# A two-layer decoder on eight cores: the second convolution multiplies out of PSUM and sums on TensorE, and a one-hot table is loaded by GpSimd's DMA queue

## The chip, the cores and the metric

The kernel runs on one Trainium2 chip, on all 8 of its NeuronCores at once. The cores do not talk to each other: each takes 2 of the 16 sequences (B = 2, 128 tokens each, so 256 tokens a core). Cores 0 to 3 are one die, 4 to 7 the other. The metric is the device time in microseconds (us) of the slowest core. In the profile PE is TensorE, PEld its weight loads, DVE is VectorE, ACT is ScalarE, POOL is GpSimd, and SP (SPq in rows) is the engine that here only issues DMAs.

## The reference, cut to what matters

```python
def reference(x, fside_S2_0, ctx_2048, ...):           # x, ctx: (16, 128, 256), float32
    x = x + L0_attn(layernorm(x))                      # 16 heads, 4 key/value heads, rope, causal
    x = x + L0_xattn(layernorm(x), k=L0_xattn_k, x1=ctx, x2=ctx)   # a long convolution ("conv0")
    x = x + L0_ffn(layernorm(x))                       # 16 experts of width 176, top 6, and a shared one
    x = x + L1_attn(layernorm(x))                      # 16 heads of 16, by Fourier transform and cumsum
    x = x + L1_xattn(k=ctx, v=ctx, q=layernorm(x))     # the second convolution ("conv1")
    x = x + L1_ffn(layernorm(x))                       # 8 experts of width 256, top 2
    return x

def L1_xattn(k, v, q, ssm_kernel, D):                  # head_dim 8, so H = 16 heads of 8 channels
    kv  = einsum('bhil,bhjl->bijhl', k, v)             # 8 x 8 pairs for each head
    y   = causal_conv(kv, ssm_kernel) + kv * D         # depends on ctx alone, not on x
    out = einsum('bijhl,bhil->bjhl', y, q)             # for each j the sum over i of y[i, j] * q[i]
    return out

def L0_ffn(x):                                         # the part the one-hot table serves
    cw = weights of the 6 chosen experts for each token            # (tokens, 16)
    for e in experts:
        y += cw[:, e] * ((silu(x @ W1.T + B1) * (x @ W3.T + B3)) @ W2.T + B2)
```

In conv1 the axis that is called time (length 128) and the channels lie swapped: (16, 128, 256) is read as channels 128 by length 256. `y` is finished before conv1 begins; what is left there is the last einsum.

## The kernel before, in words

Each engine has one instruction stream, written out by hand in the order of the stages: attention 0, convolution 0, experts 0, attention 1, convolution 1, experts 1. Nothing plans the order: the stream of an engine is what the Python functions `tensor`, `scalar`, `gpsimd`, `vector` and `sync` of each stage emit, one after another, and engines meet by semaphores. `kept`, `done`, `nt_done` and the like are such semaphores. An instruction whose semaphore is not there yet holds all that stands behind it on its engine.

**Between stages** stands a layernorm (`norm_vector`, line 182). VectorE adds the stage's result from PSUM to `x` (L191), takes the statistics (L198, L202, L206), GpSimd takes the power minus one half (`norm_gpsimd`, L236), VectorE applies it and writes `xn` (L210), and TensorE turns `xn` (`norm_turned`, L243). With `together=False` the two sequences (tiles b = 0, 1) go one behind the other.

**Convolution 1** (line 1644). `ahead.y` holds the convolved pairs in SBUF, 128 x 1024 for each of the four combinations of half c and sequence b (index a = c * B + b). They were made ahead, by TensorE on the sly in earlier stages, and the last two heads by `ahead.convolve` right before the stage. In the stage, `xn` is turned into PSUM (`ps_n`), and ScalarE copies both halves of a sequence to SBUF, `nT` (L1686). Then each half goes its own way:

- half c = 0: VectorE multiplies (`times_xn`, L1667) into `z`, and TensorE sums the eight products and turns them back at once: eight 128 x 128 matmuls of `z` against the identity, accumulated in PSUM (L1679);
- half c = 1: GpSimd multiplies (`times_xn_for_sum`, L1661) into `zs`, VectorE sums it (`tensor_reduce`, L1704) into `oT`, and TensorE turns it back (L1681).

The first of VectorE's products is run inside attention 1's layernorm, ahead of the apply of sequence 1 (`meanwhile`, L225). `keep_clock` (L168) is a run of matmuls on the identity, whose result nobody reads.

**Convolution 0** (line 971). After the layernorm GpSimd makes the low part of a weight buffer (`ring.split_lo_last`, L124) and then for 16 heads the products `c_pairs` (L1041); VectorE makes one product `c_w` (L1052); TensorE multiplies `c_w` by a mask (L1004) and then convolves the 16 heads (L356 to L358), each waiting for its `c_pairs`.

**The one-hot table** `picked` (128 x 13 x 256) spreads each token's expert weights over the hidden rows in experts 0 (L1246). TensorE wants it in the rounded type float32r. SP loads it as float32 into `pick_raw` in two DMAs (L1124, L1128), and ScalarE rounds it in four pieces (`round_picks`, one in convolution 0 and three in experts 0).

## Time and profile before

| | |
|---|---|
| time, median of 3 runs | 233.29 us (232.43 to 233.83) |
| the profiled execution | 233.15 us |
| its span on the slowest core, core 6 | 230.7 us |
| spans of the eight cores | 225.2 to 230.7 us |
| PE busy | 209.8 us (91%) |
| POOL busy | 150.8 us (65%) |
| DVE busy | 166.6 us (72%) |
| ACT busy | 127.9 us (55%) |
| the chain that ended last | PE 71%, DVE 14%, POOL 5%, issue 4%, DMA 3%, ACT 2% |

The span counts from the first to the last instruction of the slowest core; the execution's own time is 2.45 us longer. The stages of core 6 lie about so: attention 0 to 68 us, convolution 0 to 89, experts 0 to 156, attention 1 to 174, convolution 1 to 190, experts 1 to the end. A share of busy time is a mean over these stages. What an edit is worth is to be read in its own stage, from which instruction waited for which.

### The profile page before, as it was taken

The page shows a single profiled execution, that of the slowest core. Times are in us where ns is not written, and L with a number is a line of the kernel's source. Part 1 is how long each engine was busy: PE and PEld are TensorE (multiplying, and loading weights), DVE is VectorE, ACT ScalarE, POOL GpSimd, SP SyncE. Part 2 cuts the span into 40 slices and gives each one's busy share as a digit, 9 for nine tenths or more (in the row PEclk, how much of TensorE's full clock was granted, in tenths as well). Part 3 has the DMA queues.
Part 4 walks back from the last instruction along what each step waited for, and adds up shares of the span by engine and source line. Part 5 has one row for each costly group of instructions (what it writes and reads, how often), then busy time and mean ns, then how long its engine had stood idle before and what let it go on. Part 6 is the DMA issues. An engine that isn't in the chain of part 4 may idle for free.

```text
span 230.7 us, 4563 instructions; the slowest of 8 cores (225.2 to 230.7 us)
## 1 busy us (share of the span) xinstructions
PE 209.8 (91%) x1533; PEld 193.1 (84%) x1533; DVE 166.6 (72%) x372; ACT 127.9 (55%) x307; POOL 150.8 (65%) x162
## 2 busy tenths in 40 slices
PE   7689979998997999998999999969979489999994
PEld 6577769998885999988999999959558389999993
DVE  2575937799647696649999989964387965568854
ACT  2547767575863454567876577671632007677631
POOL 2358987786695896968878886774008603657841
PEclk9999999999999999999999999985999979999999
DMA  4971599913920780254456446544000003053001
GB/s 115 287 257 48 165 325 304 327 36 105 342 69 5 270 330 2 83 192 139 136 179 222 147 147 217 169 159 136 0 3 0 0 0 133 6 140 136 0 4 45
DMA packets 13814, 31.03 MB, mean 134 GB/s; under 512 B 2272, under 2 KB 6752, under 8 KB 13536
## 3 DMA queue, kind: packets, MB, share of 16 engines
q1 hardware_dynamic: 13792, 30.74, 40.3%
q8 instruction: 13, 0.21, 0.4%
q14 instruction: 9, 0.07, 0.2%
HBM read 30.48 MB, written 0.26 MB: 133 GB/s over the span
## 4 chain that ended last, share of the span: by engine, by line
PE 71%; DVE 14%; POOL 5%; issue 4%; DMA 3%; ACT 2%; SPq 0%; DVEq 0%; ACTq 0%; POOLq 0%
PE bank L108 17%; PE bank L110 16%; PE bank L109 16%; PE bank L356 3%; PE bank L357 3%; PE bank L358 3%; DMA a_w_raw<-in_L_attn_W 3%; DVE c_z L1667 2%; PE bank L611 2%; POOL a_qk L790 2%; PE bank L1679 2%; DVE xn L210 2%; PE bank L601 2%; PE bank L619 1%; PE bank L1246 1%
## 5 line engine op out<-in xcount | busy, mean ns | idle before, releaser
L124 POOL TENSOR_TENSOR f_h_l<-f_h,f_h_h 128x256 fp32r<-128x256 f32 x39 | 32.2, 826 | 26.3 <-ACT f_h_h L120 26.3
L108 PE MATMUL bank<-f_xT_h,in_h 128*128 128x256 f32 (+1 forms) x164 | 46.2, 282 | 0.0
L110 PE MATMUL bank<-f_xT_h,in_l 128*128 128x256 f32 (+1 forms) x164 | 46.0, 281 | 0.0
L109 PE MATMUL bank<-f_xT_l,in_h 128*128 128x256 f32 (+1 forms) x164 | 45.9, 280 | 0.0
L124 POOL TENSOR_TENSOR in_l<-in_raw,in_h 128x512 fp32r<-128x512 f32 x26 | 34.6, 1332 | 15.1 <-DVE a_pp L1623 13.3
L108 PEld LDWEIGHTS bank<-f_xT_h,in_h 128*128 128x128 f32 (+1 forms) x164 | 30.9, 188 | 0.0
L109 PEld LDWEIGHTS bank<-f_xT_l,in_h 128*128 128x128 f32 (+1 forms) x164 | 30.8, 188 | 0.0
L110 PEld LDWEIGHTS bank<-f_xT_h,in_l 128*128 128x128 f32 (+1 forms) x164 | 30.7, 187 | 0.0
L120 ACT ACTIVATE in_h<-in_raw 128x1024 fp32r<-128x1024 f32 x21 | 22.2, 1057 | 14.2 <-PE bank L110 13.2
L108 PE MATMUL bank<-out_h,f_h_h 128*128 128x256 f32 (+1 forms) x82 | 24.0, 293 | 3.1 <-issue 1.6
L110 PE MATMUL bank<-out_h,f_h_l 128*128 128x256 f32 (+1 forms) x82 | 23.4, 285 | 0.0
L109 PE MATMUL bank<-out_l,f_h_h 128*128 128x256 f32 (+1 forms) x82 | 23.3, 284 | 0.0
L120 ACT ACTIVATE f_h_h<-f_h 128x256 fp32r<-128x256 f32 (+1 forms) x41 | 17.0, 414 | 10.6 <-DVE f_h L1435 7.0
L124 DVE TENSOR_TENSOR out_l<-out_raw,out_h 128x512 fp32r<-128x512 f32 x16 | 21.1, 1319 | 0.1
L108 PEld LDWEIGHTS bank<-out_h,f_h_h 128*128 128x128 f32 (+1 forms) x82 | 15.7, 191 | 4.2 <-issue 2.3
L124 DVE TENSOR_TENSOR in_l<-in_raw,in_h 128x512 fp32r<-128x512 f32 x16 | 11.0, 690 | 9.6 <-ACT in_h L120 9.6
L236 POOL TENSOR_TENSOR rstd<-vare,minus_half 128x1 f32<-128x1 f32 x12 | 6.5, 550 | 14.6 <-DVE vare L206 14.6
L110 PEld LDWEIGHTS bank<-out_h,f_h_l 128*128 128x128 f32 (+1 forms) x82 | 15.8, 192 | 0.0
L109 PEld LDWEIGHTS bank<-out_l,f_h_h 128*128 128x128 f32 (+1 forms) x82 | 15.7, 192 | 0.0
L790 POOL TENSOR_TENSOR a_qk<-a_rc,a_rs 128x640 f32<-128x640 f32 x7 | 11.9, 1696 | 5.5 <-DVE a_rs L880 5.5
L727 ACT ACTIVATE a_pr<-bank,a_nmax 128x128 f32<-128x128 f32 x32 | 11.3, 370 | 4.0 <-DVE a_nmax L897 3.9
L422 POOL TENSOR_TENSOR ahead_y<-ctxT_sb 128x256 f32<-128x256 f32 x16 | 13.2, 835 | 0.0
(208 smaller groups left out, 616.8 us busy)
## 6 DMA issues: line engine op xcount, KB each, us to landing
in_raw<-in_L_in SPq DMA_DIRECT2D x21, 512.0 KB, 3.5
out_raw<-in_L_out SPq DMA_DIRECT2D x21, 256.0 KB, 3.9
taps_sb<-in_taps SPq DMA_DIRECT2D x2, 2048.0 KB, 12.6
a_wo_raw<-in_L_attn_Wo SPq DMA_DIRECT2D x4, 512.0 KB, 7.4
a_w_raw<-in_L_attn_W SPq DMA_DIRECT2D x4, 384.0 KB, 7.3
a_w_raw<-in_L_attn_W SPq DMA_DIRECT2D x2, 768.0 KB, 5.3
pick_raw<-in_pick SPq DMA_DIRECT2D x1, 896.0 KB, 7.5
pick_raw<-in_pick SPq DMA_DIRECT2D x1, 768.0 KB, 10.0
```

Of the source, the lines that this page charges most:

```text
L108: pe.matmul(out, lh, rh, start=start, stop=False, **more)
L109: pe.matmul(out, lh, rl, start=False, stop=False, **more)
L110: return pe.matmul(out, ll, rh, start=False, stop=stop, **more)
L120: return act.activation(dst, src, ACT.Copy)
L124: return eng.tensor_tensor(dst, src, hi.bitcast(F32), ALU.subtract)
L236: pool.tensor_tensor(self.rstd[:, b:b + 1], self.vare[:, b:b + 1], self.minus_half[:, 0:1], ALU.pow).then_inc(self.rstd_done, 1)
L356: pe.matmul(out[:, 0:half], near, pairs(0), start=True, stop=True)
L357: pe.matmul(out[:, half:2 * half], far, pairs(0), start=True, stop=False)
L358: return pe.matmul(out[:, half:2 * half], near, pairs(1), start=False, stop=True)
L422: pool.tensor_tensor(self.y[:, :, h * CW:(h + 1) * CW, :], by_first(of_head), by_second(of_head), ALU.mult).then_inc(self.pairs_made, 1)
L727: last = act.activation(pr[:, m % 2, h, :], ps_s[m % 2][:, h * S:(h + 1) * S], ACT.Exp, bias=nmax[:, m % 2, h:h + 1], accum_out=rsum[:, m ...
L790: pool.tensor_tensor(qk[:, :], rc[:, :], rs[:, :], ALU.add).then_inc(roped, 1)
```

## The change

Three things are done.

1. Convolution 1. All four combinations of half and sequence are now multiplied by `times_xn` and summed on TensorE. VectorE does three of them and reads the turned `xn` straight from PSUM; GpSimd does one, (c, b) = (1, 0), from a 128 x 128 copy in SBUF that ScalarE makes for it alone. GpSimd now waits until both sequences' `xn` are written. The reductions on VectorE, `zs`, `oT` and the turning back of `oT` are gone. The filler matmuls go from 11 to 3.
2. Attention 1's layernorm no longer has a product inside it; all products come behind it.
3. The table goes by one DMA from GpSimd's queue, `load_picks`, from float32 in memory to float32r in `picked`. It is issued ahead of `ring.split_lo_last` in convolution 0. The two DMAs on SP, `pick_raw` and ScalarE's four roundings are gone, and so are TensorE's waits for pieces; one wait for the whole table stands ahead of its first use.

```diff
@@ norm_vector
-            if meanwhile:
-                meanwhile()
             apply(1)
@@ convolution0
         ring.load(sp, 3)
-        expert_consts.load_late_picks(sp)
 ...
         expert_consts.split_hi(act)
-        expert_consts.round_picks(act, 0)
 ...
     def gpsimd(pool):
         core.norm_gpsimd(pool, 1)
         pool.wait_ge(core.xn_done, 2 * B)
+        expert_consts.load_picks(pool)
         ring.split_lo_last(pool, 0)
@@ ExpertConstants
-        cut = self.PIECES[0]
-        sp.dma_start(self.pick_raw[:, 0:cut, :], dram["pick0"][:, 0:cut, :]).then_inc(self.early_picks, 16)
+    def load_picks(self, pool):
+        pool.dma_start(self.picked[:, :, :], self.core.dram["pick0"]).then_inc(self.picks_loaded, 16)
@@ experts
         def unit_weights(slot, c, R, n):
-            consts.pick_ready(pe, slot)
 ...
             pe.wait_ge(sig.cellT_done, 1)
+            pe.wait_ge(consts.picks_loaded, 16)
 ...
-            if cfg.biased and c == 0 and 1 <= slot < len(consts.PIECES):
-                consts.round_picks(act, slot)
@@ convolution1
+    ON_GPSIMD = (1, 0)
+    ON_VECTOR = ((0, 0), (0, 1), (1, 1))
+
+    def times_xn(eng, c, b, turned):
+        shape, a = [P, CH, CW, CW], c * B + b
         return eng.tensor_tensor(z[:, a, :, :].rearrange("p i (h j) -> p h i j", j=CW),
                                  ahead.y[:, a, :, :].rearrange("p (h i) j -> p h i j", i=CW),
-                                 nT[:, a, :].rearrange("p (h i) -> p h i", i=CW).unsqueeze(3).to_broadcast(shape), ALU.mult)
+                                 turned.rearrange("p (h i) -> p h i", i=CW).unsqueeze(3).to_broadcast(shape), ALU.mult)
 
     def tensor(pe):
         for b in range(B):
             core.norm_turned(pe, phase, b, lambda c: ps_n[b][:, c * P:(c + 1) * P]).then_inc(nt_done, 1)
-            if b == 0:
-                core.keep_clock(pe, bank[6], 11)
+        core.keep_clock(pe, bank[6], 3)
         for b in range(B):
-            pe.wait_ge(z_done, b + 1)
-            for i in range(CW):
-                pe.matmul(ps_o[b][:, 0:P], z[:, b, i, :], ident[:, :], start=i == 0, stop=i == CW - 1)
-            pe.wait_ge(o_done, b + 1)
-            pe.transpose(ps_o[b][:, P:2 * P], oT[:, B + b, :], ident[:, :]).then_inc(back_done, 1)
+            for c in range(DC):
+                if (c, b) == ON_GPSIMD:
+                    pe.wait_ge(z_pool, 1)
+                else:
+                    pe.wait_ge(z_done, 1 + ON_VECTOR.index((c, b)))
+                for i in range(CW):
+                    last = pe.matmul(ps_o[b][:, c * P:(c + 1) * P], z[:, c * B + b, i, :], ident[:, :], start=i == 0,
+                                     stop=i == CW - 1)
+            last.then_inc(back_done, 1)
 
     def scalar(act):
 ...
+        c, b = ON_GPSIMD
+        act.wait_ge(nt_done, b + 1)
+        act.activation(nT[:, :], ps_n[b][:, c * P:(c + 1) * P], ACT.Copy).then_inc(nT_done, 1)
 
     def gpsimd(pool):
+        c, b = ON_GPSIMD
         core.norm_gpsimd(pool, phase)
         pool.wait_ge(ahead.kept, Ahead.HEAD0 + CH)
 ...
+        pool.wait_ge(nT_done, 1)
+        pool.wait_ge(core.xn_done, (phase + 1) * B)
+        times_xn(pool, c, b, nT[:, :]).then_inc(z_pool, 1)
 
+    def vector(dve):
         dve.wait_ge(ahead.kept, Ahead.HEAD0 + CH)
+        dve.wait_ge(nT_done, 1)
+        for c, b in ON_VECTOR:
+            dve.wait_ge(nt_done, b + 1)
+            times_xn(dve, c, b, ps_n[b][:, c * P:(c + 1) * P]).then_inc(z_done, 1)
```

Three places show how the streams change. A row is one instruction: its line, operation, out<-in, the shape, and in brackets the semaphores it waits for; the line numbers of the two kernels differ a little. The first place is GpSimd at the start of convolution 0, of the kernel before and then of the changed one. `xn` is the normed input, `in_l` the low part of a weight buffer, `c_pairs` the products for the heads.

```order
L236 TENSOR_TENSOR rstd<-vare,minus_half 128x1 [waits var_done] x2
L124 TENSOR_TENSOR in_l<-in_raw,in_h 128x512 [waits ring_in_hi,xn_done]
L1041 TENSOR_TENSOR c_pairs<-c_nT,ctxT_sb 128x256 [waits c0_nT_done]
L1041 TENSOR_TENSOR c_pairs<-c_nT,ctxT_sb 128x256 x2
L1041 TENSOR_TENSOR c_pairs<-c_nT,ctxT_sb 128x256 [waits c0_conv_done] x13
```

The same place of the changed kernel:

```order
L234 TENSOR_TENSOR rstd<-vare,minus_half 128x1 [waits var_done] x2
L1118 DMA picked<-in_pick 128x3328 [waits xn_done]
L124 TENSOR_TENSOR in_l<-in_raw,in_h 128x512 [waits ring_in_hi]
L1038 TENSOR_TENSOR c_pairs<-c_nT,ctxT_sb 128x256 [waits c0_nT_done]
L1038 TENSOR_TENSOR c_pairs<-c_nT,ctxT_sb 128x256 x2
```

The DMA has come in between the norm and all of GpSimd's work for the convolution.

The second place is VectorE from the last statistics of attention 1 into convolution 1, before. `bank` is PSUM, `c_z` and `c_zs` are the products, `c_oT` the reduced sums.

```order
L206 TENSOR_SCALAR vare<-mv 128x1 [waits dve_step]
L1667 TENSOR_TENSOR c_z<-ahead_y,c_nT 128x16x8x8 [waits c1_nT_done,ahead_kept]
L210 TENSOR_SCALAR xn<-x,mv,rstd 128x256 [waits rstd_done]
L1704 TENSOR_REDUCE c_oT<-c_zs 128x128 [waits c1_z_pool]
L1667 TENSOR_TENSOR c_z<-ahead_y,c_nT 128x16x8x8 [waits c1_nT_done,ahead_kept]
L191 TENSOR_TENSOR x<-x,bank 128x256 [waits c1_back_done]
L1704 TENSOR_REDUCE c_oT<-c_zs 128x128 [waits c1_z_pool]
```

And of the changed kernel:

```order
L206 TENSOR_SCALAR vare<-mv 128x1 [waits dve_step]
L210 TENSOR_SCALAR xn<-x,mv,rstd 128x256 [waits rstd_done]
L1640 TENSOR_TENSOR c_z<-ahead_y,bank 128x16x8x8 [waits c1_nt_done,c1_nT_done,ahead_kept]
L1640 TENSOR_TENSOR c_z<-ahead_y,bank 128x16x8x8 [waits c1_nt_done] x2
L191 TENSOR_TENSOR x<-x,bank 128x256 [waits c1_back_done]
```

The apply of `xn` stands first, three products follow, and the two reductions are gone.

The third place is TensorE in convolution 1, before:

```order
L243 MATMUL bank<-ident_sb,xn 128x128
L168 MATMUL bank<-ident_sb 128x128 x11
L243 MATMUL bank<-ident_sb,xn 128x128 [waits xn_done]
L243 MATMUL bank<-ident_sb,xn 128x128
L1679 MATMUL bank<-ident_sb,c_z 128x128 [waits c1_z_done]
L1679 MATMUL bank<-ident_sb,c_z 128x128 x7
L1681 MATMUL bank<-ident_sb,c_oT 128x128 [waits c1_o_done]
L1679 MATMUL bank<-ident_sb,c_z 128x128 [waits c1_z_done]
L1679 MATMUL bank<-ident_sb,c_z 128x128 x7
L1681 MATMUL bank<-ident_sb,c_oT 128x128 [waits c1_o_done]
```

And of the changed kernel:

```order
L241 MATMUL bank<-ident_sb,xn 128x128 [waits xn_done]
L241 MATMUL bank<-ident_sb,xn 128x128
L168 MATMUL bank<-ident_sb 128x128 x3
L1655 MATMUL bank<-ident_sb,c_z 128x128 [waits c1_z_done]
L1655 MATMUL bank<-ident_sb,c_z 128x128 x7
L1655 MATMUL bank<-ident_sb,c_z 128x128 [waits c1_z_pool]
L1655 MATMUL bank<-ident_sb,c_z 128x128 x7
L1655 MATMUL bank<-ident_sb,c_z 128x128 [waits c1_z_done]
L1655 MATMUL bank<-ident_sb,c_z 128x128 x7
L1655 MATMUL bank<-ident_sb,c_z 128x128 [waits c1_z_done]
L1655 MATMUL bank<-ident_sb,c_z 128x128 x7
```

Two groups of eight and two turned sums have become four groups of eight, one of which waits for GpSimd.

## Rows read from the trace of the kernel before

**Rows 1.** Span and granted clock of two cores

```profile
core 1: 226.0 us, clock 1.000
core 6: 230.7 us, clock 0.978
```

**Rows 2.** Chain of core 6 that ended last (start us, us, what), in convolution 1

```profile
178.21 2.36 DVE xn L210
```

**Rows 3.** Timeline of core 6, convolution 1 (start us, us, engine, line, out<-in)

```profile
175.56 0.41 DVE L210 TENSOR_SCALAR xn<-x,mv,rstd 128x256 f32<-128x256 f32 x1
...
176.33 0.55 POOL L236 TENSOR_TENSOR rstd<-vare,minus_half 128x1 f32<-128x1 f32 x1 [0.81 <-DVE vare L206]
...
176.99 1.23 DVE L1667 TENSOR_TENSOR c_z<-ahead_y,c_nT 128x1024 f32<-128x1024 f32 x1 [0.74 <-ACT c_nT L1686]
177.03 3.39 POOL L1661 TENSOR_TENSOR c_zs<-ahead_y,c_nT 128x1024 f32<-128x1024 f32 x1
178.13 2.44 DVE L210 TENSOR_SCALAR xn<-x,mv,rstd 128x256 f32<-128x256 f32 x1
...
180.90 1.95 PE L1679 MATMUL bank<-ident_sb,c_z 128*128 128x128 f32 x16
...
181.56 2.35 POOL L1661 TENSOR_TENSOR c_zs<-ahead_y,c_nT 128x1024 f32<-128x1024 f32 x1 [1.14 <-ACT c_nT L1686]
181.62 3.37 DVE L1667 TENSOR_TENSOR c_z<-ahead_y,c_nT 128x1024 f32<-128x1024 f32 x1
...
182.69 0.27 PE L1681 MATMUL bank<-ident_sb,c_oT 128*128 128x128 f32 x1
...
185.04 3.63 PE L1679 MATMUL bank<-ident_sb,c_z 128*128 128x128 f32 x16 [2.08 <-DVE c_z L1667]
...
188.51 0.27 PE L1681 MATMUL bank<-ident_sb,c_oT 128*128 128x128 f32 x1
...
188.82 0.42 DVE L191 TENSOR_TENSOR x<-x,bank 128x256 f32<-128x256 f32 x1 [1.63 <-PE bank L1681]
```

**Rows 4.** Timeline of core 1, the same product and the same last add

```profile
173.93 1.23 DVE L1667 TENSOR_TENSOR c_z<-ahead_y,c_nT 128x1024 f32<-128x1024 f32 x1 [0.74 <-ACT c_nT L1686]
...
184.18 0.42 DVE L191 TENSOR_TENSOR x<-x,bank 128x256 f32<-128x256 f32 x1
```

**Rows 5.** Window of core 6: length, busy of PE, PEld, DVE, ACT, POOL, then PEclk

```profile
186.00:188.00 2.00, 2.00 (x12) 2.00 (x11) 1.11 (x4) 0.00 (x0) 0.55 (x1) 0.50 0.00 0
```

**Rows 6.** Timeline of core 6, start of convolution 0

```profile
72.91 1.27 POOL L124 TENSOR_TENSOR in_l<-in_raw,in_h 128x512 fp32r<-128x512 f32 x1 [0.53 <-DVE xn L210]
72.93 1.79 DVE L1052 SCALAR_TENSOR_TENSOR c_w<-xn,skip,ctok 128x512 f32<-128x512 f32 x1
...
73.11 0.43 SPq L1124 DMA_DIRECT2D pick_raw<-in_pick  x1
73.16 1.03 PE L434 MATMUL bank<-fold_raw 128*128 128x256 f32 x4
...
74.87 1.10 PE L1004 MATMUL bank<-c_w,same_head_sb 128*128 128x512 f32 x2 [0.68 <-DVE c_w L1052]
...
75.80 0.39 PE L356 MATMUL bank<-c_pairs,taps_sb 128*128 128x128 f32 x2
```

**Rows 7.** Groups by line (out<-in xcount | busy, mean ns | idle before)

```profile
L1058 DVE TENSOR_TENSOR c_z<-bank,ctxT_sb 128x256 f32<-128x256 f32 x16 | 6.8, 424 | 2.2 <-PE bank L358 2.2
```

**Rows 8.** Convolution 0's pairs by line: ns min/median/max, first and last start

```profile
L1041 POOL TENSOR_TENSOR c_pairs<-c_nT,ctxT_sb x16: 619/625/1071, 74.1 to 84.8; 128x256 f32<-128x256 f32 x16
```

**Rows 9.** The table: first use, its second load (KB, us to landing), its roundings

```profile
100.02 0.40 PE L1246 MATMUL bank<-f_cellT,picked 128*128 128x256 f32 x2
...
pick_raw<-in_pick SPq DMA_DIRECT2D x1, 768.0 KB, 10.0
...
L120 ACT ACTIVATE picked<-pick_raw x4: 614/617/1699, 80.7 to 114.0; 128x512 fp32r<-128x512 f32 x3, 128x1792 fp32r<-128x1792 f32 x1
```

**Rows 10.** Waits of PE in experts 0, 88 to 150 us (in total, times, longest)

```profile
PE bank L108 <- issue: 0.6, 1, 0.6
```

More of the change, by code:

```diff
@@ L180, in step, with norm_vector @@
         return self.dve_steps
-    def norm_vector(self, dve, k, tile_sum=None, ready=None, together=True, between=None, meanwhile=None):
+    def norm_vector(self, dve, k, tile_sum=None, ready=None, together=True, between=None):
         done = [0] * B
@@ L1102, in __init__ @@
         self.r_both = [core.sbuf(ctx, f"r_both{k}", [P, DC, 2 * cfg.experts], F32R) for k, cfg in enumerate(layers)]
-        (self.loaded, self.early_picks, self.late_picks, self.hi_done, self.lo_done, self.picks_hi, self.cell_cleared,
-         self.cell_set) = core.sems("consts_", "loaded early_picks late_picks hi_done lo_done picks_hi cell_cleared cell_set")
-    def add_scratch(self, ctx):
-        self.pick_raw = self.core.sbuf(ctx, "pick_raw", [P, Layer0.slots, HIDDEN])
+        self.loaded, self.picks_loaded, self.hi_done, self.lo_done, self.cell_cleared, self.cell_set = core.sems(
+            "consts_", "loaded picks_loaded hi_done lo_done cell_cleared cell_set")
     def clear_cell(self, pool):
@@ L1122, in load @@
             sp.dma_start(dst, src).then_inc(self.loaded, 16)
-        cut = self.PIECES[0]
-        sp.dma_start(self.pick_raw[:, 0:cut, :], dram["pick0"][:, 0:cut, :]).then_inc(self.early_picks, 16)
-    def load_late_picks(self, sp):
-        cut = self.PIECES[0]
-        sp.dma_start(self.pick_raw[:, cut:, :], self.core.dram["pick0"][:, cut:, :]).then_inc(self.late_picks, 16)
-    def round_picks(self, act, piece):
-        lo, hi = ((0,) + self.PIECES)[piece:piece + 2]
-        act.wait_ge(self.early_picks if piece == 0 else self.late_picks, 16)
-        copy_hi(act, self.picked[:, lo:hi, :], self.pick_raw[:, lo:hi, :]).then_inc(self.picks_hi, 1)
-    def pick_ready(self, pe, slot):
-        pe.wait_ge(self.picks_hi, 1 + sum(slot >= cut for cut in self.PIECES[:-1]))
+    def load_picks(self, pool):
+        pool.dma_start(self.picked[:, :, :], self.core.dram["pick0"]).then_inc(self.picks_loaded, 16)
     def split_hi(self, act):
@@ L1586, in gpsimd @@
         ring.split_lo_alone(pool, Layer0.slots + 2)
-    def vector(dve, meanwhile):
+    def vector(dve):
         def invert(b):
@@ L1636, in vector @@
         core.norm_vector(dve, phase + 1, lambda b: ps_o[b][:, 0:D], lambda b: dve.wait_ge(out_done, b + 1),
-                         together=False, meanwhile=meanwhile)
+                         together=False)
     stage = Stage(tensor, scalar, gpsimd, vector)
@@ L1683, in scalar @@
     def scalar(act):
-        for b in range(B):
-            act.wait_ge(nt_done, b + 1)
-            act.activation(nT[:, b::B, :], ps_n[b][:, 0:D].rearrange("p (c s) -> p c s", c=DC),
-                           ACT.Copy).then_inc(nT_done, 1)
+        c, b = ON_GPSIMD
+        act.wait_ge(nt_done, b + 1)
+        act.activation(nT[:, :], ps_n[b][:, c * P:(c + 1) * P], ACT.Copy).then_inc(nT_done, 1)
     def gpsimd(pool):
+        c, b = ON_GPSIMD
         core.norm_gpsimd(pool, phase)
         pool.wait_ge(ahead.kept, Ahead.HEAD0 + CH)
-        for b in range(B):
-            pool.wait_ge(nT_done, b + 1)
-            times_xn_for_sum(pool, b).then_inc(z_pool, 1)
@@ L1708, in vector @@
         core.norm_vector(dve, phase + 1, lambda b: ps_o[b][:, 0:D], lambda b: dve.wait_ge(back_done, b + 1),
-                         together=False, between=lambda: second_half(1))
-    stage = Stage(tensor, scalar, gpsimd, vector)
-    stage.first_half = first_half
-    return stage
+                         together=False)
+    return Stage(tensor, scalar, gpsimd, vector)
 EARLY_SKIPS = 6
@@ L1739, in build @@
         consts = ExpertConstants(core, stack)
-        with ExitStack() as while_picks_load:
-            consts.add_scratch(while_picks_load)
-            with ExitStack() as ctx:
-                c0 = convolution0(core, early, ctx, ring, consts)
-            with ExitStack() as ctx:
-                f0 = experts(core, ctx, ring, consts, sig, ahead, Layer0)
+        with ExitStack() as ctx:
+            c0 = convolution0(core, early, ctx, ring, consts)
+        with ExitStack() as ctx:
+            f0 = experts(core, ctx, ring, consts, sig, ahead, Layer0)
         with ExitStack() as ctx:
```

28 lines of the change are left out of this document (5 added, 23 removed).

## The prediction

> **What bounds the kernel now.** I read the spans of the cores first: core 6 is the slowest, and its TensorE was not always granted the full clock, while core 1's was, and is 4.7 us shorter [rows 1]. So the metric is core 6's, and a saving counts there. The chain that ended last is TensorE for 71% of the span, but in convolution 1 it runs over VectorE: its one apply of `xn` stands there with 2.36 us [rows 2]. The timeline shows why [rows 3]. The product at 176.99 took VectorE 1.23 us. GpSimd's product of the same size, begun 0.04 us later, took 3.39, where the second took 2.35. VectorE's apply took 2.44 us and ended within 0.2 us of GpSimd's product. In the second round GpSimd began first, and VectorE's product took 3.37 us in place of 1.23. So two such instructions, each reading SBUF, do not run together here: the later one waits for the earlier. VectorE's products that read PSUM, in convolution 0, ran at 0.42 us for 256 elements beside a GpSimd that was always at work [rows 7, 8]. TensorE meanwhile stands idle; after 2.08 us of it, its second group of sums took 3.63 us, where the first took 1.95, at a granted clock of 0.50, the 1.2 GHz level in place of 2.4 [rows 3, 5].
>
> In convolution 0 the start is a race of two chains towards TensorE's first head at 75.80 [rows 6]: `c_w`, the mask matmul, the head; and GpSimd's `in_l`, the first `c_pairs`, the head.
>
> **Convolution 1, worked out for core 6.** GpSimd's second power ends at 176.88. The apply takes 0.41 us with no GpSimd product beside it, as sequence 0's did at 175.56 [rows 3], and there is none now, since GpSimd waits for it: 176.92 to 177.33. VectorE's three products follow. Each reads one operand from PSUM, so I take 1.23 us alone, 1.13 from start to start: the first ends at 178.48, the second at 179.61, the third at 180.74. GpSimd starts at 177.42 and needs 2.35: 179.77.
>
> TensorE's cost is a group of eight sums at 1.79 us (180.90 to 182.69, at the full clock) and there are now four in place of two. Its turning of sequence 1 and three filler matmuls end near 178.35, inside the first product. So the sums run 178.53 to 180.32, 182.11, 183.90 and 185.69. Only the first group waits: GpSimd's product is there 0.55 us before its group's turn, VectorE's others earlier still. That is the cover for the slower GpSimd, and it is thin.
>
> The add of sequence 1 began 0.31 us after the last TensorE instruction ahead of it began (188.51 to 188.82). Here that instruction begins near 185.58, so the add starts at 185.89 in place of 188.82: **2.93 us earlier on core 6**. Sequence 0's add falls at 182.4 and its norm is done by 185, so it is out of the way. What is late next is TensorE itself, 7.2 us of unbroken sums; moving more from the other engines to it would cost.
>
> A core that kept its clock gains less. On core 1 the add stood 10.25 us behind the first product's start [rows 4]; by the sum it would stand 8.90 behind that point: 1.35 us. The difference, 1.58, is the low clock's price, 3.63 less 1.79, less what the reduction hid.
>
> **The table's new path.** What leaves: two DMA issues on SP at 0.43 us, four roundings on ScalarE, 1.70 and three of 0.61 [rows 6, 9], and TensorE's piece waits. None is on the path: TensorE waited in experts 0 only 0.6 us for its own issue [rows 10]. I cost all that at 0. If ScalarE's cover went, it would be up to 3.5 us of roundings, but those are what is taken away. The data: issued near 73 and first used at 100.02, so it has 27 us; half of it took 10.0 by SP's queue [rows 9]. Cost 0 there, too, also for the two ring loads behind it on SP, which are issued earlier and share the same total of bytes.
>
> What comes: one DMA on GpSimd's queue ahead of `in_l` and of all 16 `c_pairs`. Call the time that GpSimd is held X. Before, `c_w` waited for `in_l`: it took 1.79 us and ended 0.54 after `in_l` did. With nothing to wait for it ends near 73.5. The fold matmuls hold TensorE until 74.05 or so; then the mask matmul, 0.93 from start to the head, gives a head at 74.98 [rows 6]. GpSimd's chain: 72.91 + X, 1.2 for `in_l` (the first pair began at 74.1), 0.62 for a pair [rows 8] and some 0.12 to TensorE: a head at 74.85 + X. The later of the two counts, against 75.80. So the edit costs X - 0.95, and no less than -0.82. The first 0.95 us of X are free because `c_w` no longer stands behind `in_l`. A pair takes 0.62 us and they began 0.71 apart (16 starts, 74.1 to 84.8), so TensorE sets the pace after the first and nothing piles up.
>
> X has no row. Below, SP's issue of a like load took 0.43; above, a GpSimd that touched 13 x 256 elements at the pace of `in_l` (1.22 from its start to the next for 512) would take 7.9. I take 1.27, a whole GpSimd instruction as its neighbour, since it is nearest in place and engine, and the issue touches addresses and not elements. Cost: +0.32; with 0.43 it is -0.52.
>
> The Trainium skill, "DMA: Bandwidth & Descriptors", section on latency and other measured facts, puts the first byte of a DMA from GpSimd's queue at about 1 us, for the software that writes the descriptors. No row here shows it. By an estimate from that page X is 1.0 and the cost 0.05, so the time would be 0.27 us below mine.
>
> **The sum.** 233.15 for the profiled execution, less 2.93, plus 0.32: 230.54, so **230.5 us**. The median was 233.29, 0.14 above this execution, which is less than I can resolve.
>
> **The rivals.**
>
> *The slowest core is one that had kept its clock.* Which core falls to the low level differs: core 1 did not. If the core that sets the metric was not held by the low clock in this stage, the gain is 1.35: 233.15 - 1.35 + 0.32 = 232.1. For: the runs spread over 1.4 us, about that price. Against: the slowest core shows the loss.
>
> *The clock falls during the sums.* One stretch at the low level adds 1.84 (3.63 less 1.79): 232.4. Against: TensorE's idle time in front of them shrinks to some 0.9 us, and the fall was seen behind 2.08 us of idle time.
>
> *GpSimd's product is slower in its new form.* It writes in runs of eight with steps between, not one flat row of 1024. If it takes twice 2.35, it is 1.8 us past its turn: 232.3. Against: `c_pairs`, with a repeated operand, ran at the same pace per element as `in_l` [rows 6, 8].
>
> *VectorE holds up GpSimd's DMA.* Rows 3 show the hold in both directions. `c_w` begins at 72.93, just when the DMA is being issued, and might hold it for its own 0.54 to 0.7 us: 231.2. The Trainium skill, "SBUF — State Buffer", section "SBUF: two separate sides", warns of this for a VectorE instruction in a two-port mode. `c_w` reads two tensors, and by the same page a descriptor write needs the other interface, so by that rule the time stays where it was.
>
> *Slower than before: GpSimd is held long.* One mechanism, in front of `in_l` at 72.9: the DMA is spelled out by GpSimd in software, with a change of type on the way. Every us of X above 0.95 moves convolution 0 and all after it. The gain of 2.93 is used up at X = 3.88, and from 5.05 the kernel is slower by more than 0.5%. At 7.9, the upper bound, the cost is 6.98: 237.2. For it: no GpSimd DMA stands anywhere in this trace, and nothing covers its first pairs. Against: the like issue on SP took 0.43 us for half the table [rows 6].
>
> **How the numbers follow.** Forecast 0.58; the other slowest core 0.14; low clock 0.06; slow product 0.06; held DMA 0.05; held GpSimd 0.11. About 0.5% (1.17 us) is what a measurement of this kernel tells from no change, so faster means below 232.1. That takes the forecast, the held DMA, half of the second case and a third of the next two: 0.74. Within 0.5%: 0.15. Slower: 0.11. The range goes down to 229.5 (X at 0.43 gives 229.7, and a little for a clock kept elsewhere) and up to 232.6, past the three cases near 232.3; it leaves out the long hold.
>
> **What would show it.** Right: apply of `xn` in convolution 1 at 0.4 us; three products at 1.2 us beside a GpSimd product of 2.4; 32 sums without a gap at 0.11 us a pass and PEclk 1.00 there; the last add some 9 us behind the apply's start. In convolution 0, `c_w` near 0.6 us and the first head near 76.1. Wrong: products above 2 us (PSUM does not free VectorE), TensorE waiting for GpSimd's product before the second group, `in_l` starting more than 2 us behind the second apply, or TensorE waiting for the table at the end of the router in experts 0. The forecast falls with any of these, and also if the slowest core's low clock in the stage was not what made it slowest.

## The result, and the profile after

The changed kernel took 231.16 us in the median of 22 runs, the kernel before 232.74 in 22 runs beside it: ratio 0.9899, 95% interval 0.9866 to 0.9931. In a second series of 12 runs against 35 the ratio was 0.9955 (0.9919 to 0.9992). Both intervals lie below 1. They put the gain at 2.4 and at 1.0 us, and each value lies outside the other's interval, so the size is known only as "between 1 and 2.5 us". The forecast was 230.5, in a range of 229.5 to 232.6.

The stages tell more than the whole. I measure a stage from the start of its first apply of `xn` to the start of the next stage's, on each of the eight cores, because everything else waits for these (core 6 of the kernel before: 71.07, 90.89, 158.71, 175.56, 189.62). Where I name a core at full clock, it is one whose TensorE was at 2.4 GHz through that stage. In some executions, of several kernels, a group of cores is granted less clock in experts 1 as well and takes 44.7 to 44.9 us there in place of 41.1, so small edits are judged by their stage, medians count every execution, and ratios and mean core spans leave out those in the slower state. The rows below are from the profiled execution of the second series, 230.63 us.

| stage | before | after |
|---|---|---|
| start to convolution 0 | 68.9 to 71.4 | 69.6 to 72.3 |
| convolution 0 | 19.82 on all | 19.99 on all |
| experts 0 | 67.1 to 67.8 | 67.1 to 67.9 |
| attention 1 | 14.82 at full clock, up to 16.88 | 14.82, up to 16.90 |
| convolution 1 | 12.48 on five cores, 13.40 on one, 14.07 on two | 11.20 on all |
| experts 1 to the end | 41.0 to 41.3 | 41.0 to 41.2 |

The page of the slowest core, busy time and DMA queues (packets, MB, share of 16 engines):

```profile
span 228.3 us, 4558 instructions; the slowest of 8 cores (223.8 to 228.3 us)
...
PE 209.7 (92%) x1547; PEld 192.8 (84%) x1547; DVE 160.5 (70%) x371; ACT 124.5 (55%) x302; POOL 147.4 (65%) x162
...
q0 software_dynamic: 144, 1.70, 2.0%
```

VectorE has lost 6 us, ScalarE and GpSimd some 3 each, and TensorE, the bound, nothing. The queue q0 is the table, now issued by GpSimd.

Convolution 1 in the timeline of core 2 (start us, us, engine, line, out<-in), against [rows 3]:

```profile
174.25 0.41 DVE L210 TENSOR_SCALAR xn<-x,mv,rstd 128x256 f32<-128x256 f32 x1
...
175.61 0.41 DVE L210 TENSOR_SCALAR xn<-x,mv,rstd 128x256 f32<-128x256 f32 x1 [0.67 <-POOL rstd L234]
175.94 3.48 DVE L1640 TENSOR_TENSOR c_z<-ahead_y,bank 128x1024 f32<-128x1024 f32 x3
...
176.19 1.97 POOL L1640 TENSOR_TENSOR c_z<-ahead_y,c_nT 128x1024 f32<-128x1024 f32 x1 [0.62 <-DVE xn L210]
...
177.21 7.41 PE L1655 MATMUL bank<-ident_sb,c_z 128*128 128x128 f32 x64
181.08 0.42 DVE L191 TENSOR_TENSOR x<-x,bank 128x256 f32<-128x256 f32 x1 [1.67 <-PE bank L1655]
...
184.66 0.42 DVE L191 TENSOR_TENSOR x<-x,bank 128x256 f32<-128x256 f32 x1 [2.29 <-PE bank L1655]
...
185.46 0.40 DVE L210 TENSOR_SCALAR xn<-x,mv,rstd 128x256 f32<-128x256 f32 x1
```

The second apply takes 0.41 us where it took 2.44. The three products take 1.16 each beside GpSimd's, which takes 1.97. The 32 sums (64 rows, two to each) stand without a gap for 7.41 us, and the last add begins 9.05 us behind the apply.

The start of convolution 0 on the same core, against [rows 6]:

```profile
70.92 0.41 DVE L210 TENSOR_SCALAR xn<-x,mv,rstd 128x256 f32<-128x256 f32 x1 [0.67 <-POOL rstd L234]
...
71.44 0.75 DVE L1049 SCALAR_TENSOR_TENSOR c_w<-xn,skip,ctok 128x512 f32<-128x512 f32 x1
...
71.64 0.73 POOL L1118 DMA_DIRECT2D picked<-in_pick  x1 [0.76 <-DVE xn L210]
...
72.39 1.28 POOL L124 TENSOR_TENSOR in_l<-in_raw,in_h 128x512 fp32r<-128x512 f32 x1
72.53 1.02 PE L1001 MATMUL bank<-c_w,same_head_sb 128*128 128x512 f32 x2
...
73.62 2.39 POOL L1038 TENSOR_TENSOR c_pairs<-c_nT,ctxT_sb 128x256 f32<-128x256 f32 x4
...
74.39 0.46 PE L354 MATMUL bank<-c_pairs,taps_sb 128*128 128x128 f32 x2 [0.84 <-POOL c_pairs L1038]
74.69 0.39 PE L355 MATMUL bank<-c_pairs,taps_sb 128*128 128x128 f32 x2
```

`c_w` runs at 0.75 us in place of 1.79, as it no longer stands behind `in_l`. The issue takes 0.73 us, and TensorE waits 0.84 us for the first pair: GpSimd's chain is now the later one.

### The profile page after: what moved, and what is told of

It reads as the page before. It is cut to its first block, busy times and chain, and to the rows that moved or that the text cites. A ratio compares the mean times of both kernels' runs of the same rounds, so it can differ in the third digit from the quotient of the medians.

```text
span 229.8 us, 4558 instructions; the slowest of 8 cores (223.4 to 229.8 us)
## 1 busy us (share of the span) xinstructions
PE 214.1 (93%) x1547; PEld 197.6 (86%) x1547; DVE 160.5 (70%) x371; ACT 124.6 (54%) x302; POOL 147.2 (64%) x162
## 4 chain that ended last, share of the span: by engine, by line
PE 75%; DVE 10%; POOL 6%; issue 3%; DMA 3%; ACT 2%; SPq 1%; DVEq 0%; ACTq 0%; POOLq 0%
PE bank L108 18%; PE bank L110 16%; PE bank L109 16%; PE bank L1655 3%; PE bank L354 3%; PE bank L356 3%; PE bank L355 3%; DMA a_w_raw<-in_L_attn_W 3%; PE bank L609 2%; POOL a_qk L788 2%; PE bank L599 2%; PE bank L617 1%; PE bank L1227 1%; DVE a_rc L875 1%; PE bank L432 1%
## 5 line engine op out<-in xcount | busy, mean ns | idle before, releaser
L108 PE MATMUL bank<-f_xT_h,in_h 128*128 128x256 f32 (+1 forms) x164 | 47.4, 289 | 0.0
L110 PE MATMUL bank<-f_xT_h,in_l 128*128 128x256 f32 (+1 forms) x164 | 47.2, 288 | 0.0
L109 PE MATMUL bank<-f_xT_l,in_h 128*128 128x256 f32 (+1 forms) x164 | 47.1, 287 | 0.0
L108 PEld LDWEIGHTS bank<-f_xT_h,in_h 128*128 128x128 f32 (+1 forms) x164 | 32.4, 198 | 0.0
L109 PEld LDWEIGHTS bank<-f_xT_l,in_h 128*128 128x128 f32 (+1 forms) x164 | 32.3, 197 | 0.0
L110 PEld LDWEIGHTS bank<-f_xT_h,in_l 128*128 128x128 f32 (+1 forms) x164 | 32.3, 197 | 0.0
L108 PE MATMUL bank<-out_h,f_h_h 128*128 128x256 f32 (+1 forms) x82 | 24.9, 304 | 2.6 <-issue 1.4
L120 ACT ACTIVATE f_h_h<-f_h 128x256 fp32r<-128x256 f32 (+1 forms) x41 | 17.0, 414 | 10.8 <-DVE f_h L1415 7.6
L108 PEld LDWEIGHTS bank<-out_h,f_h_h 128*128 128x128 f32 (+1 forms) x82 | 16.7, 203 | 3.8 <-issue 2.1
L110 PEld LDWEIGHTS bank<-out_h,f_h_l 128*128 128x128 f32 (+1 forms) x82 | 16.9, 206 | 0.0
L109 PEld LDWEIGHTS bank<-out_l,f_h_h 128*128 128x128 f32 (+1 forms) x82 | 16.9, 206 | 0.0
```

The costliest lines, as they stand in the source:

```text
L108: pe.matmul(out, lh, rh, start=start, stop=False, **more)
L109: pe.matmul(out, lh, rl, start=False, stop=False, **more)
L110: return pe.matmul(out, ll, rh, start=False, stop=stop, **more)
L120: return act.activation(dst, src, ACT.Copy)
```

## The experiments

Kernels of one group ran beside their own runs of the kernel before. The second convolution's stage and the first's were read on all eight cores of each profile.

**1. The changed kernel once more.** No edit.

> The changed kernel, once more, to read its stages where no die is disturbed. By my theory convolution 1 (first apply of xn to the first apply of the next stage) takes 11.2 us on every core, whatever its clock was before, and convolution 0 takes 19.99. If the gain hung on a lucky clock, some core would show 12 us or more in convolution 1. Time 230.5 to 231.5.

Convolution 1 took 11.20 or 11.21 us on all eight cores, convolution 0 19.99 to 20.00; the median was 231.03. Its slowest core, core 3, started late (72.31) and lost 1.21 us in attention 1; neither stage was touched by the change.

**2. and 3. Each part alone.** The first has only the diff's parts on the table, the second only those on convolution 1 and its layernorm.

> The kernel before with the table's new path alone. Theory (the table costs what the first head loses, and nothing else): convolution 0 takes 19.99 in place of 19.82, convolution 1 stays at 12.48 on cores at full clock and about 14.07 on those held by the low clock, experts 0 unchanged at 67.1; the time is 0.2 us above the kernel before. Rival (the freed ScalarE and SP time, or a quieter start, is a gain of its own): attention, experts 0 or convolution 0 is shorter and the time is below the kernel before by 0.5 us or more.

> The kernel before with the second convolution's change alone. Theory: convolution 1 takes 11.2 us on every core, convolution 0 stays at 19.82; the time is 1.3 to 2.9 us below the kernel before and 0.2 below the changed kernel. Rival (the two parts help each other): the gain is clearly less than that of the whole change.

| | convolution 0 | convolution 1 | median | ratio (95%) | mean core span |
|---|---|---|---|---|---|
| before | 19.82 | 12.48 to 14.07 | 231.96 | | 227.21 |
| whole change | 19.99 | 11.20 | 231.03 | 0.9955 (0.9919 to 0.9992) | 225.93 |
| table alone | 19.99 | 12.47 to 13.38 | 231.69 | 1.0020 (0.9984 to 1.0055) | 227.51 |
| convolution 1 alone | 19.82 | 11.21 | 230.22 | 0.9942 (0.9909 to 0.9974) | 225.64 |

The parts don't touch each other. The table's path costs 0.17 us in its stage and buys nothing elsewhere; the convolution brings 1.28 us where the clock was full. The last column is the mean span of all cores in the runs compared. It falls by 1.57 us for the convolution alone, 1.28 and some 0.3 that fits the cores that had lost clock, rises by 0.30 for the table alone, and falls by 1.28 for both. On the four cores that lost clock in convolution 1 with the table alone, the stage took 13.1 to 13.4 us and not the 14.07 that I had put down.

**4. The low clock apart.** The kernel before, with TensorE kept busy in the gaps of convolution 1:

```diff
             if b == 0:
-                core.keep_clock(pe, bank[6], 11)
+                core.keep_clock(pe, bank[6], 17)
 ...
             pe.transpose(ps_o[b][:, P:2 * P], oT[:, B + b, :], ident[:, :]).then_inc(back_done, 1)
+            if b == 0:
+                core.keep_clock(pe, bank[6], 9)
```

> The kernel before with more filler matmuls in convolution 1: 17 in place of 11 ahead of the first sums, and 9 more between the two groups of sums, so that TensorE stands idle less there. Nothing else is changed. It separates two parts of the gain. Theory: the price of the low clock (14.07 less 12.48, 1.59 us, on the cores that fall to it) comes from TensorE's idle time in this stage, so the stage takes about 12.5 us on all cores here and the slowest core gains at most 1.6 us; the rest (1.28) belongs to the products and the reduction, and stays lost. Rival (the clock falls for another reason, busy neighbours or the stage ahead): cores at 14 us are still there, and nothing is gained. If the fillers come in the way of the sums, the stage is longer than 12.5 on all cores.

Timeline of its core 4, TensorE:

```profile
181.58 0.27 PE L1681 MATMUL bank<-ident_sb,c_oT 128*128 128x128 f32 x1
181.69 2.17 PE L168 MATMUL bank<-ident_sb 128*128 128x128 f32 x18
183.94 2.05 PE L1679 MATMUL bank<-ident_sb,c_z 128*128 128x128 f32 x16
```

In [rows 3] TensorE stood idle for 2.08 us here and the sums then took 3.63 us; with the gap filled they take 2.05. The stage took 12.48 to 12.50 us on all eight cores, with this one among them, though it had lost clock in attention 1 (16.73 us). In the two profiles with the old convolution and the old fillers, 7 of 16 cores took 13.1 to 14.07. So the fall belongs to TensorE's gaps in this stage, and the fillers cost the stage nothing. But the time did not follow: ratio 0.9989 (0.9950 to 1.0028), mean core span 227.10 against 227.21. The 16 cores lost 7.1 us together, 0.44 us per core, and an edit worth that is within this interval. Had the slowest core lost 1.59 us here in every execution, the ratio would be near 0.993, outside the interval. The low clock's 1.59 us is real on a core that has it, and small in the metric.

**5. and 6. What frees VectorE.** First all of VectorE's products take ScalarE's copy in SBUF, in the changed kernel; ScalarE copies both halves of both sequences for it (lines not shown):

```diff
 ...
         for c, b in ON_VECTOR:
-            dve.wait_ge(nt_done, b + 1)
-            times_xn(dve, c, b, ps_n[b][:, c * P:(c + 1) * P]).then_inc(z_done, 1)
+            dve.wait_ge(nT_done, b + 1)
+            times_xn(dve, c, b, nT[:, c * B + b, :]).then_inc(z_done, 1)
```

> The changed kernel, but ScalarE copies the turned xn of both sequences to SBUF and VectorE's three products read that copy in place of PSUM. Same instructions otherwise, same sums. Theory (two products that both read SBUF do not run together on VectorE and GpSimd; the PSUM operand is what frees them): one product of VectorE or GpSimd's takes 3 us or more, TensorE waits for it, and convolution 1 takes 12.2 to 14.5 us in place of 11.20. Rival (the hold before came from the apply or the layout, not from where the operand lies): all products stay at 1.2 and 2.0 us and the stage is 11.2 to 11.6, the difference being ScalarE's copy alone.

The products by line on its core 6 (ns min/median/max, first and last start):

```profile
L1640 DVE TENSOR_TENSOR c_z<-ahead_y,c_nT x3: 1210/1218/2992, 173.3 to 177.3; 128x1024 f32<-128x1024 f32 x3
L1640 POOL TENSOR_TENSOR c_z<-ahead_y,c_nT x1: 2790/2790/2790, 173.6 to 173.6; 128x1024 f32<-128x1024 f32 x1
```

The products differ in nothing but the operand's place and the wait for its copy, and the hold is back: one product of VectorE takes 2.99 us in place of 1.16, GpSimd's 2.79 in place of 1.97. So far the theory held. Yet convolution 1 took 11.24 or 11.25 us on all cores, 0.04 more, and I had expected at least 12.2: TensorE has 7.4 us of sums to do, and the late products are still there in time. In the changed kernel the PSUM operand is worth 0.04 us of the stage.

Is it worth something where TensorE does not cover it? The kernel before, with this edit alone; the products still wait for ScalarE's copy, so nothing is ordered otherwise:

```diff
-    def times_xn(eng, a):
+    def times_xn(eng, a, turned):
 ...
-        times_xn(dve, b).then_inc(z_done, 1)
+        times_xn(dve, b, ps_n[b][:, 0:P]).then_inc(z_done, 1)
```

> The kernel before with one change: VectorE's two products of convolution 1 (L1649) read the turned xn from PSUM in place of ScalarE's copy. They still wait for that copy, so nothing is ordered otherwise; the reduction, the turn back and the table's old path stay. It splits the second convolution's change into its two halves, since the run with all products from SBUF had shown the PSUM operand to be worth 0.04 us once the sums are on TensorE. Theory (the operand frees the two engines from each other, and in the old form the hold lay on the path): the second product takes 1.2 us in place of 3.38, GpSimd's first 2.35 or less in place of 3.39, convolution 1 takes 10.0 to 11.4 us in place of 12.48 to 14.07. Rival (the gain comes from summing on TensorE alone): convolution 1 stays within 0.3 us of 12.48 where the clock is full, since the reduction and the turn still stand behind GpSimd.

Timeline of its core 0:

```profile
174.01 1.22 DVE L1667 TENSOR_TENSOR c_z<-ahead_y,bank 128x1024 f32<-128x1024 f32 x1 [0.74 <-ACT c_nT L1686]
174.05 2.35 POOL L1661 TENSOR_TENSOR c_zs<-ahead_y,c_nT 128x1024 f32<-128x1024 f32 x1
175.15 1.41 DVE L210 TENSOR_SCALAR xn<-x,mv,rstd 128x256 f32<-128x256 f32 x1
176.48 1.21 DVE L1704 TENSOR_REDUCE c_oT<-c_zs 128x128 f32<-128x1024 f32 x1
...
177.55 2.36 POOL L1661 TENSOR_TENSOR c_zs<-ahead_y,c_nT 128x1024 f32<-128x1024 f32 x1 [1.15 <-ACT c_nT L1686]
177.61 1.20 DVE L1667 TENSOR_TENSOR c_z<-ahead_y,bank 128x1024 f32<-128x1024 f32 x1
```

Row by row against [rows 3]: GpSimd's first product 2.35 us in place of 3.39, the apply 1.41 in place of 2.44, VectorE's second product 1.20 in place of 3.37. The apply still reads SBUF, and still ends just behind GpSimd's product, which ends 1.04 us earlier. Convolution 1 took 10.02 or 10.03 us on all cores. With one operand moved the stage is 1.17 us shorter than with the whole change:

| convolution 1, us | reduction and turn kept | all sums on TensorE |
|---|---|---|
| VectorE reads SBUF | 12.48 (full clock) | 11.24 |
| VectorE reads PSUM | 10.03 | 11.20 |

(The right column also has all products behind the apply, and GpSimd makes one product there, not two, in the other layout.) Either half alone shortens the stage, the sums on TensorE by 1.24 us and the operand by 2.45, and they don't add: with both it is 1.28. Once VectorE reads PSUM, the rest of the change is a loss of 1.17, and run 8 shows that it lies in the sums. In the runs the kernel with this one edit stood at 0.9933 (0.9893 to 0.9972) to the kernel before, 230.54 against 232.35 us.

**7. Is GpSimd's share needed?** All four products on VectorE, no copy on ScalarE:

```diff
-    ON_GPSIMD = (1, 0)
-    ON_VECTOR = ((0, 0), (0, 1), (1, 1))
+    ON_VECTOR = ((0, 0), (1, 0), (0, 1), (1, 1))
 ...
```

> The changed kernel with all four products on VectorE, none on GpSimd, and no copy by ScalarE. Theory (TensorE's 32 sums bound the stage, a product takes 1.16 us and its group of eight sums 1.85): convolution 1 stays within 0.1 us of 11.20 and the time is the changed kernel's. Rival (GpSimd's share is needed): the fourth product comes late, TensorE waits, the stage is 11.5 or more. Nearest bound of that: four products end 4.64 us behind their start, the fourth group is due 5.6 behind the first.

```profile
172.63 4.60 DVE L1639 TENSOR_TENSOR c_z<-ahead_y,bank 128x1024 f32<-128x1024 f32 x4
...
173.89 7.41 PE L1651 MATMUL bank<-ident_sb,c_z 128*128 128x128 f32 x64
```

This is the timeline of its core 3: four products in 4.60 us, the same 7.41 us of sums. Convolution 1 took 11.20 or 11.21 us. The ratio, from only three runs of it, was 0.9856 (0.9760 to 0.9952), too wide to rank it. GpSimd and ScalarE do nothing here that is needed.

**8. Is TensorE the bound?** The last product is summed by VectorE's reduction again, one turn on TensorE takes the place of eight sums:

```diff
-    ON_VECTOR = ((0, 0), (0, 1), (1, 1))
+    ON_VECTOR = ((0, 0), (0, 1))
+    REDUCED = (1, 1)
 ...
+                if (c, b) == REDUCED:
+                    pe.wait_ge(o_done, 1)
+                    last = pe.transpose(ps_o[b][:, c * P:(c + 1) * P], oT[:, :], ident[:, :])
+                    continue
 ...
+        times_xn_for_sum(dve, c, b, ps_n[b][:, c * P:(c + 1) * P]).then_inc(zs_done, 1)
+        dve.wait_ge(zs_done, 1)
+        dve.tensor_reduce(oT[:, :], zs[:, :, :], AX.X, ALU.add).then_inc(o_done, 1)
```

> The changed kernel with the last of the four products, (1, 1), summed by VectorE's reduction and one turn on TensorE, as before, while the other three stay on TensorE. It asks whether TensorE's 32 sums are now the bound, as my sum has it. Theory: one group of eight sums (1.85 us) leaves TensorE and a turn of 0.2 takes its place; the product and reduction end some 4.8 us behind the first product's start, before the third group's end. Convolution 1 takes 9.5 to 9.9 us in place of 11.20. Rival (the reduction reads SBUF and is held by GpSimd's product, or comes late): 10.5 us or more.

Timeline of its core 5:

```profile
176.00 5.62 PE L1669 MATMUL bank<-ident_sb,c_z 128*128 128x128 f32 x48
177.00 1.21 DVE L1643 TENSOR_TENSOR c_zs<-ahead_y,bank 128x1024 f32<-128x1024 f32 x1
178.24 1.22 DVE L1695 TENSOR_REDUCE c_oT<-c_zs 128x128 f32<-128x1024 f32 x1
...
181.46 0.27 PE L1662 MATMUL bank<-ident_sb,c_oT 128*128 128x128 f32 x1
```

The reduced sums are ready 2 us before TensorE turns them. Convolution 1 took 9.52 or 9.53 us on all cores, 1.67 less than the changed kernel. The time does not resolve it, 0.9952 (0.9893 to 1.0011) from four runs of it: on four cores of the profile experts 1 took 44.7 us or more.

**9. and 10. What the table's issue costs.** Two DMAs, of 7 and 6 slots, in place of one (TensorE waits for both):

```diff
-        pool.dma_start(self.picked[:, :, :], self.core.dram["pick0"]).then_inc(self.picks_loaded, 16)
+        for lo, hi in ((0, 7), (7, Layer0.slots)):
+            pool.dma_start(self.picked[:, lo:hi, :], self.core.dram["pick0"][:, lo:hi, :]).then_inc(self.picks_loaded, 16)
```

> The changed kernel with the table fetched by two DMAs on GpSimd's queue, of 7 and 6 of the 13 slots, in place of one. It tells what holds GpSimd. Theory (each issue has a fixed price of about 0.97 us from its start to the next instruction): in_l and the first head come 0.9 to 1.0 us later, convolution 0 takes 20.9 to 21.0. Rival (the price goes by the descriptors or bytes): the two share it and convolution 0 stays at 20.0 to 20.2. Convolution 1 11.20 by both.

```profile
71.43 1.28 POOL L1119 DMA_DIRECT2D picked<-in_pick  x2 [0.77 <-DVE xn L210]
72.72 1.28 POOL L124 TENSOR_TENSOR in_l<-in_raw,in_h 128x512 fp32r<-128x512 f32 x1
```

On its core 3 the two take 1.28 us, 0.74 and 0.54, and convolution 0 took 20.53 to 20.55 on all cores: 0.55 more than with one. That is between what I had put down for the two readings. The time does not resolve it, 0.9898 (0.9779 to 1.0017). So one slot goes in front and twelve at the end of convolution 0:

```diff
-        pool.dma_start(self.picked[:, :, :], self.core.dram["pick0"]).then_inc(self.picks_loaded, 16)
+        pool.dma_start(self.picked[:, 0:1, :], self.core.dram["pick0"][:, 0:1, :]).then_inc(self.picks_loaded, 16)
 ...
+        expert_consts.load_rest(pool)
         expert_consts.split_lo(pool)
```

> The changed kernel with the table fetched in two uneven DMAs on GpSimd: one slot of 13 where the whole table was fetched, the other 12 at the end of convolution 0, in front of GpSimd's split_lo. Two DMAs of 7 and 6 slots had cost 0.55 us more than one, and took 1.28 in place of 0.73. Theory (the price of an issue is fixed): the DMA of one slot takes about 0.73 us as the whole table's did, and convolution 0 is 19.9 to 20.0 as before, the later issue hidden. Rival (a good part of the price goes by the descriptors or bytes): it takes 0.4 us or less, and the first head and the stage come 0.2 to 0.4 us earlier.

```profile
71.77 0.74 POOL L1119 DMA_DIRECT2D picked<-in_pick  x1 [0.77 <-DVE xn L210]
...
86.71 0.60 POOL L1122 DMA_DIRECT2D picked<-in_pick  x1
```

On its core 7 one slot takes 0.74 us, as 13 did, and twelve take 0.60; convolution 0 took 20.00. This kernel was executed once; the eight cores agree to 0.01 us. The price of an issue does not go by what it moves: the first of the kernel costs 0.73 to 0.74 with 1, 7 or 13 slots, a later one 0.54 with 6 and 0.60 with 12.

**11. GpSimd's chain at the start of convolution 0.** `in_l` behind the pairs:

```diff
         expert_consts.load_picks(pool)
-        ring.split_lo_last(pool, 0)
 ...
         expert_consts.split_lo(pool)
+        ring.split_lo_last(pool, 0)
```

> The changed kernel with GpSimd's in_l (the low half of a ring slot, L1004) moved from in front of the 16 c_pairs to the end of convolution 0. Theory (the head is set by GpSimd's chain of DMA issue, in_l and first pair): the head now waits for the mask chain instead, 0.8 to 1.0 us earlier, convolution 0 takes 19.0 to 19.2 us; the low half is there in time, experts 0 stays at 67.1 to 67.8; the time is 0.8 to 1.0 us below the changed kernel. Rival (in_l is needed early in experts 0, or the 16 pairs set the pace): experts 0 grows by what convolution 0 gave, or convolution 0 stays at 19.99.

Timeline of its core 3:

```profile
72.29 0.73 POOL L1118 DMA_DIRECT2D picked<-in_pick  x1 [0.76 <-DVE xn L210]
...
73.04 3.20 POOL L1037 TENSOR_TENSOR c_pairs<-c_nT,ctxT_sb 128x256 f32<-128x256 f32 x5
73.17 1.02 PE L1001 MATMUL bank<-c_w,same_head_sb 128*128 128x512 f32 x2
...
74.03 0.38 PE L354 MATMUL bank<-c_pairs,taps_sb 128*128 128x128 f32 x2
```

TensorE goes from the mask matmul to the head without a wait. Convolution 0 took 18.91 us, 1.08 less, where I had put down 0.8 to 1.0. Experts 0 stayed at 67.1 to 67.9 on seven cores; core 6 took 68.37. TensorE in its timeline:

```profile
87.61 0.46 PE L354 MATMUL bank<-ahead_y,taps_sb 128*128 128x128 f32 x2 [0.86 <-ACT fold_w L440]
...
90.49 0.60 PE L241 MATMUL bank<-ident_sb,xn 128*128 128x128 f32 x4
```

The apply began at 89.00, and TensorE turned `xn` 1.49 us behind it, on core 3 0.59 (89.13 to 89.72) and on all cores of the changed kernel 0.47. The matmuls that convolve pairs ahead for convolution 1 stood in front; on core 6 they had waited 0.86 us for ScalarE's `fold_w`. So what is lost there goes by this work made ahead, for which the shorter stage has less room, and not by `in_l`. That the room is the reason is argued, not tried. Ratio 0.9870 (0.9780 to 0.9961), from three runs of it.

**12. Both.** Edits 8 and 11 in the changed kernel.

> The changed kernel with the two edits that shortened a stage each: GpSimd's in_l moved behind convolution 0's pairs (18.91 us in place of 19.99) and the product (1, 1) summed by VectorE's reduction (9.53 in place of 11.20). Theory (the stages add, since each ends in a norm that all else waits for): convolution 0 18.9, convolution 1 9.5, other stages unchanged; a core at full clock spans 221.3 to 221.8 us at best, the time is 2.75 below the changed kernel and 3.9 below the kernel before where no low clock differs, a ratio of about 0.983. Rival (another stage or the clock gives it back): the stages are shorter but attention 1 or experts 0 is longer, and the ratio is above 0.99.

The stages add: 18.91 or 18.92 and 9.52 or 9.53 us. Experts 0 took 67.1 to 67.9 on six cores, 68.2 and 68.6 on two; on these two TensorE turned `xn` 1.26 and 1.74 us behind the apply, so run 11's loss costs some cores up to 0.7. The ratio to the kernel before is 0.9848 (0.9804 to 0.9892), 228.59 against 231.09 us, from four runs of it; the mean core span fell by 3.85, from 227.03 to 223.18, and two stages that are 3.86 shorter at full clock say about the same. This version is faster than the kernel before and, by its stages, 2.75 us ahead of the changed one. It ran in another group than that, so there is no direct ratio of the two.

## Why the prediction was right, and where its steps missed

**The gain in convolution 1.** By the steps, 1.35 us on a core at full clock and 2.93 on one that had lost it; measured 1.28 (12.48 to 11.20) and 2.86 or so (14.06 to 11.20). The apply, the products' 1.16 us, the sums without a gap and the last add 9.05 us behind the apply came as worked out. What was late next was TensorE, as said, and run 8 shows what moving work back from it gives. One price was read unevenly: for a stretch at the low clock the prediction took 3.63 us, up to the last matmul's end, less 1.79, up to the next start. Like with like it is 3.63 less 1.95, 1.68; the stage lost 1.59.

**Its cause.** The products being freed by their PSUM operand is shown, in both directions, by runs 5 and 6. The step that let the reader think this carries the gain is not: with the operand back in SBUF the change is worth the same to 0.04 us. So products above 2 us, which the prediction named as a sign that the forecast falls, are none: run 5 had them, and TensorE's sums covered them. I looked at the change as one piece and did not ask what either half would give alone; the half that I took for its complement, the sums on TensorE, costs 1.17 us once the operand lies in PSUM.

**The slowest core.** This is the term that was mis-sized. I took 2.93 from the whole time, because the slowest core of one profile had the low clock in this stage. For that one execution the step stands. Its core 6 was last for four reasons: a start at 71.07, experts 0 at 67.83 where others took 67.13, attention 1 at 16.85, and convolution 1 at 14.06. Take from each core what its convolution 1 took above 11.20 and add 0.17 for the table, and core 6 is still the last, by this estimate at 228.0 us against 226.6 for the next: 2.7 less. What failed is to take that execution for the rule. Run 4 removed the low clock from the stage and the time did not move, so over the executions the last core owed it less than 1.59 us. By the ratios the gain was 2.4 us in the first series and 1.0 in the second, by the medians 1.58 and 0.93, against 2.61 in the sum. The rival on a slowest core that kept its clock gave 1.03. The measured gains lie on and between the two cases; the second series fits the rival, the first is nearer to the forecast by its ratio and to the rival by its medians. The stated range holds both cases, so that the time fell into it does not tell them apart. In a metric that is a maximum over cores, a loss that comes and goes counts by how often it is on the last core, not in full.

**The table.** +0.32 forecast, +0.17 measured. X, the time that `in_l` is put off, was 1.27 in the forecast and 0.97 in the trace: `in_l` starts 1.47 us behind the apply where it started 0.50 behind, 0.73 of it the issue and the rest a start that came 0.2 later. The race between the two chains was right in kind: `c_w` was freed, GpSimd's chain decides, and with `in_l` out of it (run 11) the mask's chain does. At X = 0.97 the steps give 0.02; the head came 0.08 later, as GpSimd's chain from `in_l` to it took 2.00 us and not 1.94. Another 0.08 lies behind the head's first matmuls: after the wait the next ones begin 0.30 us later (74.39 to 74.69), where they began 0.22 later without one. Together that is the stage's 0.17, to 0.01. By the Trainium skill, "DMA: Bandwidth & Descriptors", section on latency and other measured facts, about 1 us goes by before the first byte of such a DMA, and the estimate from it was 0.05. X came close to that, but by luck: what held GpSimd's stream was the issue's 0.73 us, and `in_l` followed at once. The table's first packet moved 2.8 to 5.1 us behind the issue on the eight cores, with other loads in flight, so the trace does not show the page's 1 us; the table landed 10.4 to 12.7 us behind the issue by the list of DMA issues. The long hold, the slower-than-before rival, is refuted: 0.73 for the whole table and 0.74 for one slot leave nothing to go by elements.

**The other rivals.** GpSimd's product was not slower in its new form but faster, 1.97 against 2.35. The clock did not fall during the sums on any core. `c_w` and the DMA issue overlapped for 0.55 us (`c_w` from 71.44 to 72.19, the issue from 71.64) with no hold of that length: the issue took 0.73 us there, and 0.54 in run 9 with VectorE idle beside it, 0.60 in run 10. The prediction had weighed a warning of the Trainium skill, "SBUF — State Buffer", section "SBUF: two separate sides", and held that by the same page `c_w` would not keep GpSimd from writing descriptors. The trace agrees, but for 0.13 to 0.19 us; whether these are a hold or the price of the first issue no run separates. Nothing removed from SP and ScalarE brought time, as costed.

## What to carry to other kernels

When a change does two things to one stage, cost each alone as well as both: here either gave the gain, one gave twice as much as the other, and together they gave only about what the smaller does. Where VectorE and GpSimd must work side by side, look first for an operand that already lies in PSUM, since that one-line edit freed both engines. A penalty that strikes different cores in different runs should enter a maximum over cores with the share of runs in which it decides.

## What the runs showed that I had not expected

- GpSimd's product of 128 x 1024 took 1.97 us with the repeated operand innermost and an output written in runs of eight, 2.35 in the old form; which of the two differences does it was not tried.
- A hold between VectorE and GpSimd costs both: 2.99 against 1.16 us and 2.79 against 1.97 in run 5. It moved the stage by 0.04 us.
- A DMA issue on GpSimd costs 0.54 to 0.74 us of its stream. The kernel's first took 0.74 us for one slot (128 KB) and 0.73 for 13 (1,664 KB).
- What lost the clock points to TensorE's 2.08 us without work ahead of the second group of sums, which begins 9.48 us behind the first apply. On the seven cores that fell, the granted clock went to 0.50 from 9.4 to 10.8 us behind it. In run 6, where the second group follows the first turned sums at once, no core had the low clock in this stage, with no more fillers than before.
